# Attention and routed experts in one kernel: batch loop written out, table scatters and shared weights moved, high rows on ScalarE

## What was changed

- The loop over the last three batches is written out on GpSimd, ScalarE, VectorE and TensorE (the loop over heads 2 to 11 of the first batch stays).
- VectorE computes the slots of one tile of tokens in each of the periods 8 to 11; GpSimd's scatters are laid over the periods 9 to 15, three or four a period and one in period 12, and the nine without indices are gone.
- In the last batch the slots of the four tiles are mixed with the shared expert's products.
- The shared expert's up weights and rows go to places of warena that belong to heads 0 to 10, and are issued once the low weights of head 7 of the last batch are made; the down weights have a semaphore of their own, awaited before the first down product.
- The copy of the rows into their high part moves from VectorE to ScalarE; VectorE's low part comes before the low part of the next weights.
- The last batch's transposes of normed rows come before the first down product.

```diff
...
@@ -54,9 +54,7 @@
 NACT = 5
 SKIP = 8192.0
 NOTOK = 4096
-SPREAD = {9: (0, 3), 10: (3, 6), 11: (9, 6), 12: (15, 6), 13: (21, 3)}
-BLANK = 9
-NOSLOT = 16384
+SPREAD = {9: (0, 3), 10: (3, 4), 11: (7, 4), 12: (11, 1), 13: (12, 4), 14: (16, 4), 15: (20, 4)}
 
 
 def build(nc, x, wqkv, wo, qkw, cossin, ct, wmod, gate, sgu, sd, wgu, wd, out):
@@ -174,13 +172,14 @@
         holdv = sb("holdv", [P, 8])
 
 
-        shr = warena[:, 0:TT * D].rearrange("p (i d) -> p i d", i=TT)
-        acts = warena[:, 3072:3072 + NACT * T].rearrange("p (m t) -> p m t", m=NACT)
-        sg = warena[:, 5632:5632 + 2 * T].rearrange("p (a t) -> p a t", a=2)
-        sgus = warena[:, 6656:6656 + KC * 2 * MS].rearrange("p (k u m) -> p k u m", k=KC, u=2)
-        h2t = warena[:, 8064:8064 + B * KC * T].rearrange("p (b k t) -> p b k t", b=B, k=KC)
+        half = H * 3 * DH
+        sgus = warena[:, 0:KC * 2 * MS].rearrange("p (k u m) -> p k u m", k=KC, u=2)
+        shr = warena[:, 1536:1536 + TT * D].rearrange("p (i d) -> p i d", i=TT)
+        acts = warena[:, 2560:2560 + NACT * T].rearrange("p (m t) -> p m t", m=NACT)
+        sg = warena[:, 5120:5120 + 2 * T].rearrange("p (a t) -> p a t", a=2)
+        h2t = warena[:, half:half + B * KC * T].rearrange("p (b k t) -> p b k t", b=B, k=KC)
         sds = wos[:, 8:11, :]
-        w95t = warena[0:E, 1024:1024 + NTOK]
+        w95t = warena[0:E, half + 4096:half + 4096 + NTOK]
         lastf = vx[0:E, 192:193]
         o95 = vx[0:E, 648:904]
         xg = arena2[:, 0:XR * RW].rearrange("p (u d) -> p u d", u=XR)
@@ -190,7 +189,7 @@
         act = xnf[0:C, 0:2 * M].rearrange("p (u m) -> p u m", u=2)
         actt = xnf[0:MC, 512:512 + 4 * C].rearrange("p (u m c) -> p u m c", u=2, m=2)
         orow = wos[0:C, 0:RING, :]
-        accs = [warena[:, (a + 1) * NT * D:(a + 2) * NT * D].rearrange("p (i d) -> p i d", i=NT) for a in range(NACC)]
+        accs = [warena[:, a * NT * D:(a + 1) * NT * D].rearrange("p (i d) -> p i d", i=NT) for a in range(NACC)]
 
 
         tri = sb("tri", [P, P])
...
@@ -307,17 +305,22 @@
                 sp.wait_ge(s["h2s_rdy"], b + 1)
                 sp.dma_start(h2t_d[bass.ds(b, 1)].squeeze(0), h2s.rearrange("p k t -> p (k t)")).then_inc(s["h2t_out"], 16)
 
-                sp.wait_ge(s["tabw"], 16 * (TT * K * (b + 1) + BLANK))
+            with sp.Fori(0, B - 2) as b:
+                batch_out(b)
+                sp.wait_ge(s["tabw"], 16 * TT * K * (b + 1))
                 sp.sem_inc(s["tab_free"], 1)
-
-            sp.wait_ge(s["wl_rdy"], B * H)
+            batch_out(B - 2)
+
+            sp.wait_ge(s["wl_rdy"], cnt(B - 1, 7))
             sp.wait_ge(s["h2t_out"], 16 * (B - 1))
             sp.dma_start(sgus, sgu).then_inc(s["ld_sh"], 16)
             sp.dma_start(h2t[:, 0:B - 1].rearrange("p b k t -> p b (k t)"), h2t_d[0:B - 1].rearrange("b p n -> p b n")).then_inc(s["ld_sh"], 16)
             sp.wait_ge(s["y_rdy"], cnt(B - 1, 11))
-            sp.dma_start(sds[:, 0:2, :], sd[0:2 * P, :].rearrange("(m p) d -> p m d", p=P)).then_inc(s["ld_sh"], 16)
-            sp.dma_start(sds[0:MS - 2 * P, 2, :], sd[2 * P:MS, :]).then_inc(s["ld_sh"], 16)
-
+            sp.dma_start(sds[:, 0:2, :], sd[0:2 * P, :].rearrange("(m p) d -> p m d", p=P)).then_inc(s["ld_sd"], 16)
+            sp.dma_start(sds[0:MS - 2 * P, 2, :], sd[2 * P:MS, :]).then_inc(s["ld_sd"], 16)
+
+            sp.wait_ge(s["tabw"], 16 * TT * K * (B - 1))
+            sp.sem_inc(s["tab_free"], 1)
             sp.wait_ge(s["hmod"], 2 * B)
             sp.dma_start(h2_rows[:, B - 1], pay[:, :, 0:D]).then_inc(s["h2_out"], 16)
             sp.wait_ge(s["h2s_rdy"], B)
...
@@ -455,16 +458,16 @@
                 if static and p == H - 4 and not is_last(b):
                     ln_rstd(ln1(b + 1))
                 first, many = SPREAD[p] if static and p in SPREAD and has_before(b) else (0, 0)
-                if many == 6:
-                    table(ik[first:first + 3])
-                    first += 3
+                if many == 4:
+                    table(ik[first:first + 1])
+                    first += 1
                 if not (is_last(b) and static and p >= H - 2):
                     norms(b, p + 2)
                 if many:
-                    if p == 9:
-                        pool.wait_ge(s["slot_rdy"], TT * b)
+                    if p < SIDE:
+                        pool.wait_ge(s["slot_rdy"], TT * b if p == SIDE - 1 else TT * (b - 1) + (first + min(many, 3) - 1) // K + 1)
                         hold(1)
-                    table(ik[first:first + 3])
+                    table(ik[first:first + min(many, 3)])
 
             ln_rstd(0)
             norms(0, 0)
@@ -473,9 +476,8 @@
                 period(0, p)
             with pool.Fori(2, SIDE) as p:
                 period(0, p)
-            pool.wait_ge(s["carry"], 3)
             pool.wait_ge(s["tables"], 16 * (1 + NACC))
-            with pool.Fori(0, B - 1) as b:
+            for b in range(B - 1):
                 for p in range(SIDE, H):
                     period(b, p)
                 for p in range(SIDE):
@@ -528,6 +530,13 @@
                 a.wait_ge(s["ones_rdy"], 1)
                 act_(dst, ps[:, 0:TT, 2 * DH:3 * DH], ACT.Copy).then_inc(s["v_copied"], 1)
 
+            def h_high(b):
+
+                if has_before(b):
+                    a.wait_ge(s["qkv_rdy"], cnt(b - 1, H - 1))
+                a.wait_ge(s["h_full"], KC * (b + 1))
+                act_(hth[:], xn[:].rearrange("p i d -> p (i d)").rearrange("p (k t) -> p k t", k=KC), ACT.Copy).then_inc(s["h_high"], 1)
+
             def weights_high(b, n):
 
                 if some(cnt(b, n - 1)):
@@ -581,6 +590,8 @@
                     route_exp(b - 1)
                 if not (is_last(b) and isinstance(p, int) and p >= H - 2):
                     take(b, p + 2)
+                    if static and p == H - 3 and not is_last(b):
+                        h_high(b + 1)
                     if not (is_last(b) and static and p == H - 3):
                         weights_high(b, p + 3)
                 if static and p == 8 and has_before(b):
...
@@ -702,10 +714,9 @@
 
             full = xn[:].rearrange("p i d -> p (i d)").rearrange("p (k t) -> p k t", k=KC)
 
-            def h_split(b):
+            def h_low(b):
 
                 v.wait_ge(s["h_full"], KC * (b + 1))
-                cp(hth[:], full).then_inc(s["h_high"], 1)
                 v.wait_ge(s["h_high"], b + 1)
                 tt(htl[:], full, hth[:].bitcast(F32), ALU.subtract).then_inc(s["ht_rdy"], KC)
 
@@ -861,17 +872,21 @@
 
                 v.wait_ge(s["tab_free"], b + 1)
                 v.wait_ge(s["probs"], b + 1)
-                for i in range(TT):
-                    for k in range(K):
-                        ins = nc.vector.scalar_tensor_tensor(out=hit[:, k, :], in0=iotae[:], scalar=eif[:, i * K + k:i * K + k + 1], in1=slotm[:, i, :],
-                                                             op0=ALU.is_equal, op1=ALU.mult, accum_out=slotf[:, i * K + k:i * K + k + 1])
-                        step(b, ins, k == K - 1)
-                    cp(sloti[:, i * K:(i + 1) * K], slotf[:, i * K:(i + 1) * K]).then_inc(s["slot_rdy"], 1)
-
-            def route_pairs(b):
+
+            def route_tile(b, i):
+
+                for k in range(K):
+                    ins = nc.vector.scalar_tensor_tensor(out=hit[:, k, :], in0=iotae[:], scalar=eif[:, i * K + k:i * K + k + 1], in1=slotm[:, i, :],
+                                                         op0=ALU.is_equal, op1=ALU.mult, accum_out=slotf[:, i * K + k:i * K + k + 1])
+                    step(b, ins, k == K - 1)
+                cp(sloti[:, i * K:(i + 1) * K], slotf[:, i * K:(i + 1) * K]).then_inc(s["slot_rdy"], 1)
+
+            def route_over(b):
 
                 step(b, nc.vector.scalar_tensor_tensor(out=over, in0=over, scalar=1.0 / SKIP, in1=sel, op0=ALU.mult, op1=ALU.mult))
                 step(b, tt(w95[:, bass.ds(b * TT, TT), :], over, pay[:, :, D:TOK], ALU.mult))
+
+            def route_last(b):
 
                 step(b, tt(tmp, sel, e3(iotat1[:, bass.ds(b * TT, TT)], E), ALU.mult))
                 step(b, nc.vector.tensor_reduce(rmax, tmp.rearrange("p i e -> p e i"), X, ALU.max))
...
@@ -911,12 +925,20 @@
                     if p == 2:
                         h2_scaled(b - 1)
                         h2_modulated(b - 1)
-                    if 4 <= p < 4 + len(route):
-                        if p == 4:
-
-                            v.wait_ge(s["h2_out"], 16 * b)
-                            v.wait_ge(s["h2s_rdy"], b)
-                        route[p - 4](b - 1)
+                    if p == 4:
+
+                        v.wait_ge(s["h2_out"], 16 * b)
+                        v.wait_ge(s["h2s_rdy"], b)
+                    if p in route:
+                        route[p](b - 1)
+                    if 8 <= p < 8 + TT:
+                        route_tile(b - 1, p - 8)
+                    if p == 9:
+                        route_over(b - 1)
```

(46 more changed lines are left out.)

## The computation

```python
h = _layernorm(x) * (1 + ca) + sa
x = x + ga * attn(h)            # 16 heads of 128, tanh cap 50, causal
h = _layernorm(x) * (1 + cb) + sb
x = x + gb * ffn(h)
# attn, for each head
q, k, v = h @ wq.T, h @ wk.T, h @ wv.T
q, k = rope(rmsnorm(q)), rope(rmsnorm(k))
p = softmax(50 * tanh(q @ k.T * scale / 50), masked above the diagonal)
out = (p @ v) @ wo.T
# ffn
scores = softmax(x @ gate.T)
topk_w, topk_i = top 6 of 64, from the best 3 of 8 groups
slot = topk_i * 96 + min(position in the expert, 95)
buf[slot] = x[token]
out = (silu(buf @ Wg.T) * (buf @ Wu.T)) @ Wd.T     # per expert
y = sum(out[slot] * topk_w)
shared = silu(x @ Sg.T) * (x @ Su.T) @ Sd.T        # (M = 352)
return y + shared
```

## The kernel as it stood

| what | value |
|---|---|
| median of the runs | 1161.46 us |
| the profiled execution's own time | 1160.57 us |
| its span | 1158.8 us |
| mean granted TensorE clock | 0.977 of full speed |
| TensorE (PE) busy | 1036.8 us, 89% |
| VectorE (DVE) busy | 613.2 us, 53% |
| ScalarE (ACT) busy | 493.5 us, 43% |
| GpSimd (POOL) busy | 416.7 us, 36% |
| PE busy from 240 to 340 us | 100.00 of 100 us |
| PE busy from 890 to 1160 us | 199.98 of 270 us, DMA share 0.77 |

### Its profile

The page is one execution under the profiler, slowest core; times in us unless marked ns, Lnnn a source line. Parts: engine busy times, 40 slices in busy tenths (PEclk is TensorE's granted clock), DMA queues, the critical chain, the costliest instruction groups (busy, mean ns, idle before and its releaser), DMA issues.

```text
span 1158.8 us, 18069 instructions
## 1 busy us (share of the span) xinstructions
PE 1036.8 (89%) x5813; PEld 859.1 (74%) x5813; DVE 613.2 (53%) x1429; ACT 493.5 (43%) x905; POOL 416.7 (36%) x601
## 2 busy tenths in 40 slices
PE   4999999999999999999999999996879887777774
PEld 4689898899989889988888899895545554444443
DVE  3674546566586567578565856853374211111116
ACT  1355555455545455554544565454220222333320
POOL 2232224432225643222763322374026143444440
PEclk9999999999999999999999999998899999999995
DMA  9960000001001100100110000002010598889866
GB/s 364 340 210 0 0 0 1 1 1 38 1 1 53 71 18 1 37 1 1 68 43 8 19 19 1 1 19 83 10 55 5 134 233 211 224 224 234 227 131 217
DMA packets 59189, 95.74 MB, mean 83 GB/s; under 512 B 8203, under 2 KB 41750, under 8 KB 58608
## 3 DMA queue, kind: packets, MB, share of 16 engines
q1 hardware_dynamic: 46880, 80.66, 21.7%
q0 software_dynamic: 12240, 14.16, 6.4%
HBM read 62.17 MB, written 42.15 MB: 90 GB/s over the span
## 4 chain that ended last, share of the span: by engine, by line
PE 72%; DMA 12%; DVE 9%; issue 3%; POOL 1%; ACT 1%; SPq 0%; DVEq 0%; POOLq 0%; ACTq 0%
PE ps L1145 21%; PE ps L1168 11%; PE ps L1192 11%; DMA wds<-in_wd 9%; PE ps L1181 9%; PE ps L1357 4%; PE ps L1229 3%; PE ps L1372 3%; PE ps L1154 2%; PE ps L1175 2%; PE ps L1157 2%; DVE arena L866 2%; PE ps L1304 2%; DMA acc<-wos,arena 1%; PE ps L1126 1%
## 5 line engine op out<-in xcount | busy, mean ns | idle before, releaser
L392 POOL TENSOR_TENSOR holdp<-neghalf 128x1 f32<-128x1 f32 x139 | 30.1, 216 | 508.7 <-DVE ss L760 267.8
L541 ACT ACTIVATE prob<-ps,rn 128x512 f32<-128x512 f32 (+3 forms) x256 | 121.1, 526 | 178.4 <-PE ps L1168 178.3
L1145 PE MATMUL ps<-wh,hth 128*128 128x384 f32 x512 | 177.8, 347 | 8.5 <-DVE wl L714 4.6
L760 DVE TENSOR_REDUCE ss<-arena 128x8 f32<-128x1024 f32 x64 | 78.1, 1220 | 198.4 <-ACT arena L525 198.3
L1145 PE MATMUL ps<-wh,htl 128*128 128x384 f32 x512 | 172.4, 337 | 0.0
L1145 PE MATMUL ps<-wl,hth 128*128 128x384 f32 x512 | 172.3, 337 | 0.0
L1168 PE MATMUL ps<-qt,kt 128*128 128x512 f32 (+3 forms) x512 | 149.6, 435 | 11.6 <-DVE arena L779 5.8
L525 ACT ACTIVATE arena<-ps 128x1024 f32<-128x1024 f32 x64 | 65.6, 1025 | 221.4 <-PE ps L1145 221.4
L1192 PEld LDWEIGHTS ps<-vx,prob 128*128 128x128 f32 x1280 | 152.9, 191 | 4.0 <-POOL prob L439 0.8
L1192 PE MATMUL ps<-vx,prob 128*128 128x129 f32 (+1 forms) x1280 | 153.4, 274 | 0.5 <-POOL prob L439 0.5
L504 POOL DMA_INDIRECT acc<-wos,arena x64 | 90.2, 1409 | 142.4 <-ACT wos L649 105.0
(11 more groups left out here) (165 smaller groups left out, 1605.1 us busy)
## 6 DMA issues: line engine op xcount, KB each, us to landing
wgus<-in_wgu SPq DMA_DIRECT2D x64, 352.0 KB
wds<-in_wd SPq DMA_DIRECT2D x64, 176.0 KB
slot_rows<-pay SPq DMA_DIRECT2D x1, 7728.0 KB, 35.5
arena<-slot_rows SPq DMA_DIRECT2D x64, 120.8 KB, 3.3
warena<-in_wqkv SPq DMA_DIRECT2D x1, 4992.0 KB, 20.2
acc<-zrow SPq DMA_DIRECT2D x2, 2048.0 KB, 30.1
warena<-acc SPq DMA_DIRECT2D x8, 512.0 KB, 7.5
wos<-in_wo SPq DMA_DIRECT2D x1, 2048.0 KB, 28.3
```

Source lines behind the costliest of these rows:

```text
L541: act_(prob[:, OFF[j]:OFF[j] + w], sflat[:, OFF[j]:OFF[j] + w], ACT.Tanh, scale=rn[:, bass.ds(head(n), 1), TT + j:TT + j + 1].squeeze(1)). ...
L760: nc.vector.tensor_reduce(ss[:].rearrange("p (c i) -> p i c", c=2), sq, X, ALU.add).then_inc(s["ss_rdy"], 1)
L1145: last = mm(ps[:, i, 0:3 * DH], hp[:, k, i * P:(i + 1) * P], wp[:, k, :], start=(k == 0 and m == 0), stop=(k == KC - 1 and m == 2))
```

## Measured

The kernel now needs 3.0% less time.

The kernel after takes 1129.59 us (median of 4 runs, 1128.71 to 1133.01), the kernel before beside it 1163.45 us (4 runs, 1160.77 to 1168.13): a ratio of 0.9702, with a 95% interval of 0.9672 to 0.9732. Between the medians lie 33.9 us. The profiled span goes from 1158.8 to 1127.0 us, TensorE's busy time from 1036.8 to 1030.5 us, and the mean granted clock from 0.977 to 0.982.

A forecast was written before the change was run, and what follows sets the result against it. TensorE was taken to set the pace from 40 to 790 us. Gains of 14.5 + 9 + 1 + 5 = 29.5 us gave a forecast of 1132 us, 8 times in 10 between 1125 and 1143.

The forecast's parts named there:

- The hand-over: From attention to the shared expert: TensorE's 11.6 us wait for down weights and 2.9 us of slow matmuls go, 14.5 us.
- The changes of batch: TensorE's gaps between batches, from issue at loop jumps and VectorE's late scaling of q: 9 of some 11 us go.
- The high rows on ScalarE: Moving this copy from VectorE shortens one chain by about a microsecond and lengthens another; counted as 1 us gained.
- The shared expert behind attention: TensorE's 4.7 us wait for a VectorE product goes, as products now come between the tiles' slots: 5 us.
- The way to the other side: Written-out code stalls 2 us in every other of 48 heads, 48 us lost, giving 1180 us; slower given 0.03.

## Afterwards

### Why the prediction was right in sum, and where its steps were wrong

The forecast was 1132 us (1125 to 1143) and 29.5 us less than before; measured were 1129.59 us, 33.9 us less between the medians, and a span 31.8 us shorter. Two things made the measured gain, in about equal parts. At the hand-over from attention to the shared expert 14.7 us went: SyncE no longer waits for the third batch's scatters before it issues the shared loads, and with that wait put back ahead of the loads, and the scatters in their old periods, the same stage took 12.4 us more, while the old periods of the scatters alone cost it nothing. Attention became 15.2 us shorter for TensorE, which sets the pace there; undone one by one, the spread of the slots is worth 6.0 us, the written-out loop 3.9 us, the copy on ScalarE 2.8 us and the spread of the scatters 0.9 us. That is 13.6 of 15.2 us; the rest was not isolated.

- The hand-over, said to give 14.5 us (11.6 us of wait, 2.9 us of slow matmuls behind it): the size held, 14.7 us. The reason failed, and so the number held by luck: the diff also moved SyncE's wait for the scatters, which the forecast did not count. The prediction put the late loads down to their issue "only when the last head's projection weights are dead" and to the common wait. Those weights were done at 788.9 us; SyncE stood until 803.5 us at a wait for GpSimd's scatters, one place earlier in its queue. With the loads issued only behind the very last weights again, and all of them awaited together, TensorE did not wait, and the stage took 6.91 us against 6.90 us. So the new places and the new semaphore, to which the forecast gave the gain, brought none of it.
- The changes of batch, said to give 9 of 11 us: the mechanisms held (slots in one run, jumps, scatters in runs of three: 6.0, 3.9 and 0.9 us when undone singly). The term was mis-sized: 12.4 us came, the 15.2 us of attention less 2.8 us for the copy below. It was taken from two stretches of 100 us, in which 9.9 us came; 2.1 us came at the slots of the last run of them, and some 0.4 us at the first change of batch, both outside these stretches.
- The high rows on ScalarE, said to give 1 us: mis-sized. With the copy back on VectorE, the step that holds the change of batch took 13.13 us instead of 12.23 us, three times; VectorE had the low weights, the copy and the low rows in one line in front of TensorE. The trace of the kernel before has this wait for the low rows by name, 3.9 us in three waits.
- The shared expert behind attention, said to give 5 us: this step failed. 0.4 us came, less than the 1.9 us by which the stage differs among eight kernels with the same code in it. The named wait did go, from 4.69 to 0.32 us, and the eight matmuls behind it took 3.70 us instead of 5.21 us, 5.9 us in all. But the semaphores by which TensorE tells that matmuls are done moved late, 1.6 to 8.3 us behind the ends of its last products, so that VectorE and ScalarE were late. Before the last down product TensorE waited 4.65 us instead of 1.40 us and then ran 24 matmuls in 7.08 us instead of 5.46 us, at a mean granted clock of 0.79 from 872 to 880 us: 4.9 us lost. A wait of 1.68 us for the normed rows replaced one of 1.11 us, another 0.6 us. This part put alone into the kernel before gave a ratio of 0.9982 (0.9962 to 1.0001), so 2 us, at most 4.4; taken out of the kernel after, it cost the stage 4.8 us. Among traces that all have late completions the part was thus worth nearly its 5 us; against the trace of the kernel before, which has none, it was worth nothing. Why completions come late stays open: they come with the new order in a kernel with its loops intact, and with the old order in written-out code, so neither is needed for them; only the one trace of the kernel before, which has neither, is without. That trace is also the only one with nearly all landings of the scatters recorded, and so a part of the recording is not excluded.
- The way to the other side, stalls of the written-out code in every other head: none showed. The undisturbed step of a head is 11.59 to 11.60 us in the loop and out of it; it is the same in the loop over the first batch's heads 2 to 11, which jumps back after every head in both kernels. The idle time for "issue" that the batch loop had, 1.90 and 2.15 us at its two jumps, was gone, and came back as 1.65 and 1.64 us with TensorE's loop alone. The Trainium skill, in "Runtime: NRT & Kernel Launch", section "Instruction fetch mechanics", says that instructions are fetched ahead in sequence and that a taken branch to a place outside the fetched pages must wait for a fetch; the trace agrees, with these four stretches at jumps and none between them.

That the sum came so near is luck in part: two misses of opposite sign, 5 us too much behind attention and 5 us too little in it, cancelled, and the 14.5 us came by a way that the forecast did not name. Either miss alone would have left the time inside the range.

### What to carry to other kernels

Where a load lands late, follow the chain back through the queue that issued it: an earlier wait in the same queue, here for scatters that the load has nothing to do with, can hold it longer than the condition written next to it. Where one engine is the bottleneck, measure the step of its loop and list the steps that are longer than the plain one; each excess (1.9, 2.0, 0.9 us here) led to one cause that could be undone by itself. A wait that is removed near the end of a stage should be followed to that stage's end before its time is added to the sum.

### What the runs showed of the hardware

- TensorE's completions can reach waiting engines well behind the matmuls that the trace shows, and then together: of two products of 3.5 us each, one after the other, the semaphore steps came at 869.02 and 869.11 us, 5.0 and 1.6 us behind their ends, and ScalarE's two activations ran back to back from 869.04 us. Such steps are in ten of eleven traces here, while or just after the last batch's scatters ran; the eleventh, of the kernel before, has the same 24 scatters and none. Their cause is open, and so is what part the recording has in them: these ten traces hold about half of the scatters' landings, the eleventh nearly all.
- A jump back of a loop on TensorE with sixteen heads a pass cost 1.6 to 2.2 us of idle time, each time, and one with a single head a pass nothing that the step of 11.59 to 11.60 us shows; the long loop on the three other engines as well cost attention nothing more.
- Behind an idle time of 11.63 us eight matmuls, which take 3.4 us up to the next one without a wait, took 6.4 us, at a mean granted clock of 0.59 from 813 to 820 us; behind one of 10.55 us they took 5.1 us, at 0.70 from 797.7 to 803 us. At 2.4 GHz the clock is 1, at 1.2 GHz it is 0.5; so what a wait costs behind itself differs by how much of the work runs at the lower level.
